# A decoder layer: cross-attention scores in plain fp32 row groups, and bf16 products in TensorE's first waits with the weight chain from round 0

## The edit

In cross-attention one copy Qx of the queries (128 rows: 64 of each head of the pair) and one transposed context kvT (the same 64 rows twice) take the place of QA, QB, KA and KB. Each score product is plain fp32 with 64 rows, the two heads in row groups 0 to 63 and 64 to 127, into two banks. The negated maxima, in a high and a low part, are transposed to rows of both groups (mrow) and added by an fp32r product with ones. VectorE reduces two heads' banks with one instruction and ScalarE exponentiates two banks with one. The order within a unit is now maxima, the last unit's transposed maxima, exponent products, query, maxima, exponent products; the reciprocal stands between the two reductions. GpSimd no longer blanks QB.

Ahead of the first load TensorE does nine bf16 products of 512 columns on ones, one more before round 0 and two in each of rounds 0 to 3; their results are never read. Both batches' halves and all values are made before round 0, and the weight chain runs two rounds earlier (`chain_am(r // 2)`, `chain_bu(r // 2)`). Batch 1's query copy moves from VectorE to ScalarE. The context's load moves from GpSimd's queue to SyncE's, after the first wu.

```diff
+                if g == 0:
+                    sp.dma_start(kvb_sb[:].rearrange("p j c -> p (j c)"), kvb).then_inc(ld_kv, 16)
...
+            def keep_warm(k, bank_no):
+
+                for _ in range(k):
+                    pe.matmul(bank(bank_no), ones_b[:, 0:P], ones_b[:], start=True, stop=True)
+
+            def values(tt):
+                for t in (2 * tt, 2 * tt + 1):
+                    mm = pe.matmul(ps[:, 6 + tt, (t % 2) * D:(t % 2) * D + D], lat[0:DC, t * P:(t + 1) * P], WvT,
+                                   start=True, stop=True)
+                mm.then_inc(v_ps, 1)
+
+            pe.wait_ge(ones_b_ready, 1)
+            keep_warm(9, 7)
             pe.wait_ge(ld_f1, 16)
             latents(0)
             pe.wait_ge(ld_f1b, 16)
             latents(1)
             pe.wait_ge(ld_f2, 16)
+            pe.wait_ge(chain_zero, 1)
             halves(0)
-
-            def values(tt):
-                for t in (2 * tt, 2 * tt + 1):
-                    mm = pe.matmul(ps[:, 6 + tt, (t % 2) * D:(t % 2) * D + D], lat[0:DC, t * P:(t + 1) * P], WvT,
-                                   start=True, stop=True)
-                mm.then_inc(v_ps, 1)
+            halves(1)
+            values(0)
+            values(1)
+            keep_warm(1, 3)
...
                 if p == 0:
-                    pe.wait_ge(v_sb, 2)
+                    pe.wait_ge(v_sb, 1)
                     pe.wait_ge(k_sb, 4)
-                    pe.wait_ge(q_sb, 4)
-                    pe.wait_ge(chain_zero, 1)
+                    pe.wait_ge(q1_sb, 2)
...
-                if r == 0:
-                    halves(1)
-                    values(0)
-                if r == 1:
-                    values(1)
                 if r in (7, 9):
                     context_T((r - 7) // 2)
-                if r % 2 == 0 and 2 <= r <= 2 * NPAIR + 2:
-                    chain_am(r // 2 - 1)
-                if r % 2 == 1 and 3 <= r <= 2 * NPAIR + 1:
-                    chain_bu((r - 3) // 2)
+                if r % 2 == 0 and r <= 2 * NPAIR:
+                    chain_am(r // 2)
+                if r in (0, 1, 2):
+                    keep_warm(2, 4)
...
+                if r % 2 == 1 and r < 2 * NPAIR:
+                    chain_bu(r // 2)
+                if r == 3:
+                    keep_warm(2, 4)
...
-            def xmax(n, r):
-                b = n // NPAIR
-                hh, qt = r // 2, r % 2
-                u = 4 * n + r
-                s = n % NQ
-                if r == 0:
-                    pe.wait_ge(qzero, n + 1)
-                    pe.wait_ge(qhi_sb, 4 * n + 4)
-                    pe.wait_ge(qlo_sb, 2 * n + 2)
-                if u == 0:
+            def xmax(n, qt):
+
+                b, s = n // NPAIR, n % NQ
+                if qt == 0:
+                    pe.wait_ge(xq_sb, n + 1)
+                if n == 0 and qt == 0:
                     pe.wait_ge(max_sb, 2 * NGRP)
-                    pe.wait_ge(kvT_lo, 2)
-                    pe.wait_ge(KB_sb, 2)
-                if u >= 2:
-                    pe.wait_ge(xmax_sb, u - 1)
-                q = slice(qt * P, qt * P + P)
-                o = bank(u % 2)
-                pe.matmul(o, QA[:, s, hh, q], KA[:, b * LK:(b + 1) * LK], start=True, stop=False)
-                pe.matmul(o, QB[:, s, hh, q], KB[:, b * LK:(b + 1) * LK],
-                          start=False, stop=True).then_inc(xmax_ps, 1)
+                    pe.wait_ge(kvT_sb, 2)
+                if n >= 1 or qt >= 1:
+                    pe.wait_ge(xmax_sb, 2 * n + qt)
+                for hh in range(2):
+                    rows = slice(DC * hh, DC * hh + DC)
+                    mm = pe.matmul(bank(hh), Qx[rows, s, qt * P:(qt + 1) * P], kvT[rows, b * LK:(b + 1) * LK],
+                                   start=True, stop=True, tile_position=(DC * hh, 0))
+                mm.then_inc(xmax_ps, 1)
 
             def xmaxT(n):
 
                 pe.wait_ge(xmsplit_sb, n + 1)
-                pe.wait_ge(qlo_sb, 2 * min(NUNIT, n + 3))
+                pe.wait_ge(xq_sb, min(NUNIT, n + 3))
                 if n >= 1:
-                    pe.wait_ge(xm_sb, 2 * n)
+                    pe.wait_ge(xm_sb, n)
                 for qt in range(2):
-                    mm = pe.transpose(ps[0:4, 6, qt * P:(qt + 1) * P],
-                                      xmsplit[:, n % 4, qt, :, :].rearrange("p h s -> p (h s)"), ident)
+                    mm = pe.transpose(ps[:, 6, qt * P:(qt + 1) * P], xmsplit[:, n % 2, qt, :], ident)
                 mm.then_inc(xmT_ps, 1)
 
-            def xexp(n, kc):
-                b = n // NPAIR
-                u = NKC * n + kc
-                s = n % NQ
-                if kc == 0:
-                    pe.wait_ge(xm_sb, 2 * n + 2)
-                if u == 0:
+            def xexp(n, kp):
+
+
+                b, s = n // NPAIR, n % NQ
+                if kp == 0:
+                    pe.wait_ge(xm_sb, n + 1)
+                if n == 0 and kp == 0:
                     pe.wait_ge(exp_sb, 2 * NGRP)
-                if u >= 2:
-                    pe.wait_ge(xexp_sb, u - 1)
-                k0 = b * LK + kc * P
-                o = bank(2 + u % 2)
-                pe.matmul(o, KA[:, k0:k0 + P], QA[:, s, :, :], start=True, stop=False)
-                pe.matmul(o, KB[:, k0:k0 + P], QB[:, s, :, :], start=False, stop=True).then_inc(xexp_ps, 1)
+                    pe.wait_ge(ones_ready, 1)
+                if n >= 1 or kp >= 1:
+                    pe.wait_ge(xexp_sb, 2 * n + kp)
+                for i in range(2):
+                    k0 = b * LK + (2 * kp + i) * P
+                    for hh in range(2):
+                        rows = slice(DC * hh, DC * hh + DC)
+                        pe.matmul(ps[:, 2 + hh, i * SEQ:(i + 1) * SEQ], kvT[rows, k0:k0 + P], Qx[rows, s, :],
+                                  start=(i == 0), stop=False, tile_position=(DC * hh, 0), skip_group_check=True)
+                for hh in range(2):
+                    rows = slice(DC * hh, DC * hh + DC)
+                    mm = pe.matmul(bank(2 + hh), ones_r[rows, :],
+                                   mrow[rows, n % 4, :].unsqueeze(1).broadcast_to([DC, 2, SEQ]),
+                                   start=False, stop=True, tile_position=(DC * hh, 0), skip_group_check=True)
+                mm.then_inc(xexp_ps, 1)
...
-                    if n < NUNIT:
-                        xmax(n, r)
-                    if LAG <= n < NUNIT + LAG:
-                        xexp(n - LAG, r)
+                    if n < NUNIT and r % 2 == 0:
+                        xmax(n, r // 2)
+                    if r == 0 and 1 <= n <= NUNIT:
+                        xmaxT(n - 1)
+                    if LAG <= n < NUNIT + LAG and r % 2 == 1:
+                        xexp(n - LAG, r // 2)
+                    if r == 1 and n + 2 < NUNIT:
+                        query(n + 2)
...
-            def query_hi(n):
+            def query_out(n):
                 act.wait_ge(q_ps, n + 1)
-                for rows in range(2):
-
-                    for hh in range(2):
-                        h = slice(DC * hh, DC * hh + DC)
-                        o = h if rows == 0 else slice(DC * (1 - hh), DC * (1 - hh) + DC)
-                        a.activation(QA[o, n % NQ, hh, :], ps[h, query_bank(n), 0:SEQ], ACT.Copy).then_inc(qhi_sb, 1)
-
-            def xexp(n, kc):
-                u = NKC * n + kc
-                act.wait_ge(xexp_ps, u + 1)
-                if u == 0:
+                a.activation(Qx[:, n % NQ, :], ps[:, query_bank(n), 0:SEQ], ACT.Copy).then_inc(xq_sb, 1)
+
+            def xexp(n, kp):
+                act.wait_ge(xexp_ps, 2 * n + kp + 1)
+                if n == 0 and kp == 0:
                     act.wait_ge(pv_done, NGRP)
-                if kc == 0 and n >= 2:
+                if kp == 0 and n >= 2:
                     act.wait_ge(xpv_done, n - 1)
                     act.wait_ge(xadd_sb, 3 * n - 3)
-                a.activation(probs[:, n % 2, kc, :], ps[:, 2 + u % 2, :], ACT.Exp).then_inc(xexp_sb, 1)
...
+                a.activation(probs[:, n % 2, 2 * kp:2 * kp + 2, :].rearrange("p k (h q) -> p h k q", h=2),
+                             ps[:, 2:4, :].rearrange("p h (k q) -> p h k q", k=2), ACT.Exp).then_inc(xexp_sb, 1)
...
-                    a.activation(QB[DC:DC + 4, n % NQ, hh, :], ps[0:4, 6, 0:SEQ], ACT.Copy,
-                                 scale=own_rows[:, hh:hh + 1]).then_inc(xm_sb, 1)
-
-            query_hi(0)
-            query_hi(1)
+                a.activation(mrow[:, n % 4, :], ps[:, 6, 0:SEQ], ACT.Copy).then_inc(xm_sb, 1)
...
+            v.memset(ones_b[:], 1.0).then_inc(ones_b_ready, 1)
             v.memset(ps[:, 5:7, :], 0.0).then_inc(chain_zero, 1)
-            v.memset(KB[:].bitcast(F32), 1.0).then_inc(ones_ready, 1)
+            v.memset(ones_r[:].bitcast(F32), 1.0).then_inc(ones_ready, 1)
...
-            def query_lo(n):
-                for hh in range(2):
-                    dve.wait_ge(qhi_sb, 4 * n + 4)
```

(130 more changed lines are left out.)

45 lines of the change are left out of this document (9 added, 36 removed).

## What the kernel has to compute

```python
def attn(h):                      # 16 heads of 16, LAT = 64; h is (2, 256, 256)
    q_half = (h @ Wq_down.T + bq_down) @ Wq_up.T + bq_up
    k_half = (h @ Wkv_down.T + bkv_down) @ Wk_up.T + bk_up
    q, k = [concat([z, rotary(z)]) for z in (q_half, k_half)]
    v = (h @ Wkv_down.T + bkv_down) @ Wv_up.T + bv_up
    return softmax(q @ k.T / 4) @ v @ Wo.T + bo          # per head

def xattn(hq, kv_c):              # 16 heads, 512 context rows of 64 numbers
    q_big = einsum('bshk,hkq->bshq', (hq @ Wq.T).reshape(b, s, 16, 128), w_kc_q)
    kv_rope = kv_c * cos + rotate_half(kv_c) * sin
    q_r = einsum('bshq,hqr->bhsr', q_big, W_qr)
    k_r = einsum('bld,hdr->bhlr', kv_rope, W_kr)
    attn = softmax(einsum('bhsr,bhlr->bhsl', q_r, k_r))
    ctx_c = einsum('bhsl,bld->bhsd', attn, kv_rope)
    return einsum('bhsd,hkd->bshk', ctx_c, w_kc_kv).reshape(b, s, 2048) @ Wo.T

x1 = layernorm(x + attn(x))
x2 = layernorm(x1 + xattn(x1, ctx_512))
y  = layernorm(x2 + moe(x2))      # 8 experts, top 2 of the sigmoid scores, bf16, and a shared fp32 expert
```

## Where the time went without the edit

| What | Value |
|---|---|
| Time, median of 3 runs | 298.05 us (295.73 to 298.5) |
| Time of the profiled execution, and its span | 297.78 us, 295.9 us |
| PE busy | 262.3 us, 89% of the span |
| DVE, ACT, POOL busy | 189.3, 132.4, 105.5 us |
| Chain that ended last | PE 61%, DVE 25%, ACT 6% |
| Granted TensorE clock, tenths, in 40 slices of 7.4 us | 9955569999999985596899999999999999999999 |

### Profiler output for the unedited kernel

The page is one execution under the profiler, slowest core; times in us unless marked ns, Lnnn a source line. Parts: engine busy times, 40 slices in busy tenths (PEclk is TensorE's granted clock), DMA queues, the critical chain, the costliest instruction groups (busy, mean ns, idle before and its releaser), DMA issues.

```text
span 295.9 us, 4526 instructions
## 1 busy us (share of the span) xinstructions
PE 262.3 (89%) x1664; PEld 180.9 (61%) x1664; DVE 189.3 (64%) x339; ACT 132.4 (45%) x274; POOL 105.5 (36%) x133
## 2 busy tenths in 40 slices
PE   2889999999999987999889888889988799898791
PEld 2546756666765654877556656667765577566570
DVE  2274236666613257588867778877466889856884
ACT  1211335544422243666555565554435253545570
POOL 4384900000210031367545554444534455002022
PEclk9955569999985596899999999999999999999999
DMA  7997000000000156000000000000000000000011
GB/s 262 417 417 321 2 0 2 2 0 3 3 0 0 55 87 128 0 0 0 2 0 2 0 0 4 0 0 2 0 0 0 2 1 0 3 0 2 0 37 35
DMA packets 4341, 13.27 MB, mean 45 GB/s; under 512 B 480, under 2 KB 992, under 8 KB 4192
## 3 DMA queue, kind: packets, MB, share of 16 engines
q1 hardware_dynamic: 3744, 10.37, 9.0%
q0 software_dynamic: 432, 2.10, 3.3%
q10 hardware_dynamic: 144, 0.52, 0.5%
HBM read 14.04 MB, written 0.52 MB: 49 GB/s over the span
## 4 chain that ended last, share of the span: by engine, by line
PE 61%; DVE 25%; ACT 6%; issue 5%; DMA 2%; POOL 1%; POOLq 0%; DVEq 0%; ACTq 0%
DVE xrcp L1194 7%; PE ps L460 7%; PE ps L727 5%; PE ps L655 4%; PE ps L675 4%; PE ps L569 3%; ACT QA L978 3%; DVE xs L1237 3%; DVE xmneg L1176 3%; PE ps L742 3%; PE ps L676 3%; PE ps L509 3%; PE ps L532 3%; PE ps L703 3%; PE ps L702 3%
## 5 line engine op out<-in xcount | busy, mean ns | idle before, releaser
L988 ACT ACTIVATE probs<-ps 128x512 f32<-128x512 f32 x64 | 38.3, 598 | 54.6 <-PE ps L703 54.0
L1176 DVE TENSOR_REDUCE xmneg<-ps 128x1 f32<-128x512 f32 x64 | 42.9, 686 | 13.8 <-PE ps L676 13.7
L381 POOL TENSOR_TENSOR psums<-psums,probs 128x512 f32<-128x512 f32 x30 | 38.5, 1284 | 16.9 <-ACT probs L988 15.1
L675 PE MATMUL ps<-KA,QA 128*128 128x512 f32 x64 | 31.0, 484 | 11.0 <-DVE xmneg L1176 10.1
L377 POOL TENSOR_TENSOR psums<-probs 128x512 f32<-128x512 f32 x15 | 19.2, 1281 | 46.1 <-ACT probs L988 46.1
L727 PE MATMUL ps<-probs,kv_dup 128*64 128x256 f32 x256 | 31.2, 385 | 0.0
L978 ACT ACTIVATE QA<-ps 64x256 fp32r<-64x256 f32 x64 | 24.2, 379 | 14.8 <-PE ps L655 13.6
L1194 DVE RECIPROCAL xrcp<-ps 128x256 f32<-128x256 f32 x16 | 28.1, 1756 | 3.5 <-PE ps L714 3.2
L920 ACT ACTIVATE probs<-ps 128x1024 f32<-128x1024 f32 x16 | 16.4, 1024 | 26.6 <-PE ps L475 26.6
L1074 DVE TENSOR_REDUCE mpad<-ps 128x4 f32<-128x1024 f32 x16 | 19.4, 1210 | 12.8 <-PE ps L460 12.8
L1169 DVE TENSOR_TENSOR QB<-ps,QA 64x256 fp32r<-64x256 f32 x32 | 13.4, 419 | 21.6 <-ACT QA L978 21.0
(11 more groups left out here) (134 smaller groups left out, 468.8 us busy)
## 6 DMA issues: line engine op xcount, KB each, us to landing
wu_sb<-in_wu SPq DMA_DIRECT2D x4, 640.0 KB, 11.8
wm_sb<-in_wm SPq DMA_DIRECT2D x4, 512.0 KB, 12.5
wb_sb<-in_wb SPq DMA_DIRECT2D x4, 384.0 KB, 10.8
wa_sb<-in_wa SPq DMA_DIRECT2D x4, 256.0 KB, 10.3
w13T<-in_w POOLq DMA_DIRECT2D x1, 1024.0 KB, 7.9
f_sb<-in_f ACTq DMA_DIRECT2D x1, 512.0 KB, 4.9
kvb_sb<-in_kvb POOLq DMA_DIRECT2D x1, 512.0 KB, 7.5
x_nat<-in_x_rows SPq DMA_DIRECT2D x1, 512.0 KB, 14.1
```

The source lines that it names most:

```text
L381: g.tensor_tensor(psums[:, s, :], psums[:, s, :], probs[:, s, kc, :], ALU.add).then_inc(xadd_sb, 1)
L675: pe.matmul(o, QA[:, s, hh, q], KA[:, b * LK:(b + 1) * LK], start=True, stop=False)
L988: a.activation(probs[:, n % 2, kc, :], ps[:, 2 + u % 2, :], ACT.Exp).then_inc(xexp_sb, 1)
L1176: v.tensor_reduce(xmneg[:, n % 4, qt, hh:hh + 1], ps[:, u % 2, :], AX.X, ALU.max, negate=True).then_inc(xmax_sb, 1)
```

## On the chip

Run time went down by 3.6%.

The changed kernel took 286.89 us (median of 4 runs, 286.51 to 299.19) against 297.67 us before: the ratio is 0.964, 95% interval 0.958 to 0.970, so about 10.8 us less. The profiled execution took 286.51 us with a span of 284.8 us.

A forecast was written before the change was run, and what follows sets the result against it. The prediction took TensorE at 1.2 GHz to limit the first waits, with VectorE and ScalarE bounding the rounds once it held 2.4 GHz, and TensorE to limit cross-attention. Sum: 298 - 3 - 3 - 7 - 3 + 2 = 284 us, 80% range 272 to 296.

The forecast's parts named there:

- the first waits: Stretch from 15 to 44 us, TensorE at 1.2 GHz: 7 us less by clock, 3 less by weight chain, 2 more by products.
- The clock's term: From 15 to 44 us: TensorE's work takes half the time if bf16 products hold 2.4 GHz; counted 7 us less.
- The chain's term: Early rounds of self-attention: the weight chain's earlier start fills TensorE's waits, 3 us less.
- The cost of the bf16 products: Early rounds of self-attention: the added products on ones cost 2 us more.
- The scores' term: Cross-attention: 0.5 to 1.0 us more TensorE work per unit, 0.83 us wait gone; 3 us less over sixteen units, 3 by copies.
- shorter stage ends: Cross-attention's start and end: single copies of queries and maxima shorten them by 3 us.
- The way to the other side: Clock still falls to 1.2 GHz, row groups overlap poorly, 1 us more per unit: about 308 us; slower by over 1%: 0.07.

## Review

### Why the total was right and its two halves were not

The forecast was 284 us and the kernel took 286.9, against 297.7 before. The agreement is luck: it comes from errors that nearly cancel. The forecast gave 8 us to the first waits and 6 us to cross-attention. The time ahead of cross-attention's first query fell by 18.0 us, and cross-attention cost 6.8 beside the kernel before and 7.8 beside the same early part.

**The main cause: TensorE's clock in the first 44 us.** Before, it was granted 1.2 GHz (0.50) between 15 and 37 us, and 0.63 from 37 to 44; after, 2.4 GHz (1.00) throughout. Round 16 of self-attention began at 72.2 us in place of 84.1, which is 11.9 of the 18.0 us. With the bf16 products alone taken out the clock was 0.50 again, round 16 began at 84.2 us and the kernel took 303.8 us. With the weight chain alone put back to rounds 2 to 18 the clock was 0.50 again, round 16 began at 87.9 us and the kernel took 302.4 us. The Trainium skill's page "TensorE: Matmul & The Clock Gate", section "What's actually happening", says that "the default state is throttled, and activity releases the throttle". The traces agree with it in part. The first products of 64 rows took 2.08 us for eight before, and 2.00 us for sixteen behind nine bf16 products. But with the late chain the grant stayed at 0.50 between 22 and 30 us with TensorE busy for all 8.00 us.

**The clock's term was under-sized.** The prediction said that VectorE and ScalarE would bound the rounds once TensorE was at full speed, and counted 7 us. The trace after shows TensorE busy 7.00 of 7.00 us at 1.00 both from 15 to 22 and from 30 to 37 us: it stayed the bound. Without the bf16 products round 16 began 12.0 us later.

**The end of self-attention had no term.** From round 16 to the first query it took 17.7 us before and 11.6 after, 6.1 us less. Before, the mean grant was 0.55 from 85 to 101.8 us, and the chain's last steps stood there too. With the same late chain at a grant of 1.00 this stretch took 11.0 us, so up to 6.7 us of it were the low clock; after, all but one of the chain's steps are gone from it, and the grant was 0.59 in its last 8 us. Why the clock fell there in some kernels and not in others was not tested.

**The chain's term was given the wrong reason.** It was put at 3 us, for filling waits, beside the clock. With the chain late and 29 bf16 products of about its length in rounds 0 to 3 in its place, the clock stayed at 1.00 in the profiled execution and round 16 began 1.6 us behind the changed kernel; with the chain late and only 8 products there it began 15.7 us behind. The chain's start pays by keeping TensorE at work, and two savings that each need the other can't be added: at round 16 the early chain without the products brought nothing (84.2 us against 84.1), and the products without the early chain lost 3.8. Two of the four executions of the kernel with 29 products took 296 to 297 us at a mean grant of 0.95 against 0.98 in the others, and where the clock fell in them isn't known.

**The cost of the bf16 products was not measured apart.** The prediction charged 2 us for the eight in the rounds. In the trace after two of them, at 14.92 us, move the next product to 15.36, 0.22 us each, with TensorE busy for all of the window that follows; by that eight take 1.8 us, which agrees with the charge.

**The scores' term had the wrong sign.** What was read from one ordinary unit was right. Plain fp32 in row groups brought 0.5 us more TensorE work per unit (maxima 1.06 and 0.96 us, exponent products 1.29 and 1.19, together 4.50 against 3.96), the 0.83 us wait for VectorE's maxima went, and the unit fell from 8.46 to 8.24 us. The step that failed was to multiply that by sixteen and to add 3 us for shorter stage ends. The kernel with the early part and the old cross-attention took 280.1 us, 6.8 less than with the new one, and its cross-attention was 7.8 us shorter in the trace. Beside it eight ordinary units gained 0.9 us together. The stretch from the first query to the first values lost 4.0 us: one reduction now holds both banks, and TensorE waits up to 1.96 us for it. The two units with output projections lost 1.9 us. There, I believe, the old wait had been filled with projections and the new scores' extra work is bare; no run tested that. The next unit gained 2.2 and the one after it lost 4.9 us: the reciprocal of 1.75 us had been moved ahead of the normalisation of x2, TensorE waited 2.70 us for that, and then ran some microseconds at 1.2 GHz (mean grant 0.67 from 223.8 to 228.9 us, and four maxima records at 2.08 us in place of 1.13). With the reciprocal put behind the normalisation in two units, the wait and the slow records were gone and the kernel took 282.2 us, 4.7 us less.

The way to the other side was summed as about 308 us; with the prediction's own terms, 16 us more for the scores and no gain from the clock, it is 298 + 16 - 3 - 3 + 2 = 310. Its first half, a clock that still falls, is what either part of the early change alone gave.

**What stays open.** The new scores alone, with the early part as before, gave 302.8 us against 300.4, and the ratio of the shorter executions (1.011, interval 0.995 to 1.027) holds 1. That they cost time rests on the other pair, 280.1 and 286.9 us, measured in two sets beside 298.2 and 297.7 us for the kernel before, and on the length of cross-attention in the traces: 160 to 161 us in both kernels with the old scores, 167 to 171 us in all five with the new ones in the same order. Between the repaired order and the old scores 3.2 us of that length remain (163.4 and 160.2): the first units lose 3.9 and the projections 1.9, and the others gain 2.6. The halves and values ahead of round 0 and the context's load stood in every kernel with bf16 products or an early chain; no run took them out alone.

### What to carry to other kernels

When a stretch shows a granted clock of 0.50 with TensorE busy most of the time, try filling the waits ahead of it and count its matmuls at half their length if the clock holds; real work moved forward fills them as well as products on ones do, and a few products that leave gaps may bring nothing (302.4 us here). A saving read from one ordinary iteration isn't multiplied by all of them: look at the iterations with extra work, and at what now stands in front of a result that another engine waits for. Where a change has two halves, time each by its marks in the trace, as a right total may hide two wrong terms, and run each half beside the other's new form: the first units of the kernel before had a low clock of their own, and beside it the new scores seemed to cost 1.4 us there and not 4.0.

### What the runs showed of the hardware

The clock fell after short waits. With the chain late, TensorE was busy 6.72 of 7.60 us, the rest being a wait of 0.88, then waited 0.78 more, and the same eight records went from 1.13 to 2.08 us. Such waits alone don't settle it: in cross-attention before, TensorE waited 0.83 us in a unit of 8.46 us and the grant stayed at 1.00. Once low, it stayed low although TensorE was busy 8.00 of 8.00 and 7.00 of 7.00 us. How long differs between executions: with the old early part it ended by 44 us in one trace and at about 100 us in another.

The granted clock of the first microseconds can't be taken at its word. The row says 1.00 from the start in every kernel, but before, eight records of 64 rows and 256 columns took 2.08 us at 9.24 us and eight of the same 1.13 us at 13.54. So durations of one kind of record are the check on the clock row.

A VectorE operation can take three times as long while GpSimd is adding. The normalisation of a tile (SBUF to SBUF) started at 222.32 us, 0.05 us after a GpSimd addition of 1.26 us, and took 1.36 us; both ended within 0.2 us of each other. At 220.18 us in the kernel with the reciprocal moved, with GpSimd idle, it took 0.40 us. So 0.96 us of the 2.70 us wait came from this. It isn't a single case: the same normalisation took 1.37 us at 213.90 us in the changed kernel and 1.22 us at 228.63 us in the kernel before, each within 0.3 us of the start of an addition. The Trainium skill's page "SBUF — State Buffer", section "SBUF: two separate sides", calls the port pair that the two engines share "an exclusive lock, not a bandwidth split"; these durations agree with it.
